# A conditional 1x1 convolution with residual: loops on three engines, one masked product, transfers two at a time

## The edit

GpSimd, VectorE and ScalarE run their main parts as loops in hardware (`Fori`), with slot, quad and bias column picked by registers, as TensorE did before. GpSimd does the two masked products of a quad as one instruction, with the blocks and the mask broadcast. The store is issued within ScalarE's loop. Two semaphores (WAYS) replace the ten of the loads, and two the ten of the stores: load n waits until load n-2 has landed, store n until store n-2 has landed.

```diff
+    WAYS = 2
-        x_in = [sem(f"x_in{k}") for k in range(SLOTS)]
+        x_in = [sem(f"x_in{k}") for k in range(WAYS)]
-        stored = [sem(f"stored{k}") for k in range(SLOTS)]
+        stored = [sem(f"stored{k}") for k in range(WAYS)]
         def sync_program(sp):
             for n in range(EIGHTS):
+                if n >= WAYS:
+                    sp.wait_ge(x_in[n % WAYS], 16 * (n // WAYS))
                 if n >= SLOTS:
-                    sp.wait_ge(stored[n % SLOTS], 16 * (n // SLOTS))
+                    sp.wait_ge(stored[n % WAYS], 16 * ((n - SLOTS) // WAYS + 2))
...
-                    sp.dma_start(slot(n), x_eights[n]).then_inc(x_in[n % SLOTS], 16)
+                    sp.dma_start(slot(n), x_eights[n]).then_inc(x_in[n % WAYS], 16)
...
-            def stage_blocks(g):
-                if g >= PAIR:
-                    pool.wait_ge(multiplied, g - PAIR + 1)
-                for u in range(2):
-                    last = nc.gpsimd.tensor_scalar(staged_blocks[:, g % PAIR, :, :, u, :].rearrange("p a e q -> p (a e) q"),
-                                                   blocks[:, g, :, :, :].rearrange("p a e q -> p (a e) q"),
-                                                   sample_mask[:, u:u + 1], None, ALU.mult)
-                last.then_inc(blocks_staged, 1)
+            def stage_x(j, k):
+                nc.gpsimd.tensor_copy(staged_x[:, j, :, :].rearrange("p r h -> p (r h)"),
+                                      ring[:, bass.ds(k, 1), j, :, :].rearrange("p n r h -> p (n r h)")).then_inc(x_staged, 1)
+
+            def stage_blocks(j, g):
+                nc.gpsimd.tensor_tensor(staged_blocks[:, j, :, :, :, :].rearrange("p a e u q -> p (a e) u q"),
+                                        blocks[:, bass.ds(g, 1), :, :, :].rearrange("p n a e q -> p (n a e) q").unsqueeze(2)
+                                        .to_broadcast([P, 4, 2, Q]),
+                                        sample_mask[:].unsqueeze(1).unsqueeze(3).to_broadcast([P, 4, 2, Q]),
+                                        ALU.mult).then_inc(blocks_staged, 1)
...
-            for g in range(PAIR, QUADS):
-                if g == SOON:
-                    pool.wait_ge(blocks_ready, 2)
-                stage_blocks(g)
-                stage_x(g)
+            pool.wait_ge(x_in[1], 16)
+            for j in range(2):
+                pool.wait_ge(multiplied, j + 1)
+                stage_blocks(j, 2 + j)
+                stage_x(j, 1)
+            pool.wait_ge(blocks_ready, 2)
+            with pool.Fori(0, EIGHTS // WAYS - 1) as m:
+                for e in range(WAYS):
+                    pool.wait_ge(x_in[e], 16 * m + 2 * 16)
+                    for j in range(2):
+                        pool.wait_ge(multiplied, 2 * WAYS * m + 2 * WAYS + 2 * e + j - PAIR + 1)
+                        stage_blocks(j, 2 * WAYS * m + 2 * WAYS + 2 * e + j)
+                        stage_x(j, (WAYS * m + WAYS + e) % SLOTS)
...
-            for n in range(EIGHTS):
-                for g in range(2 * n, 2 * n + 2):
-                    act.wait_ge(multiplied, g + 1)
+
+            def evict(n):
+                for j in range(2):
+                    act.wait_ge(multiplied, 2 * n + j + 1)
                     for i in range(2):
-                        last = nc.scalar.activation(place(g, i, 1 - i), out_row(g, i, 1 - i), ACT.Identity,
-                                                    bias=bias_mixed[half(1 - i), 1, g:g + 1])
+                        last = nc.scalar.activation(ring[half(i), bass.ds(n % SLOTS, 1), j, 1 - i, :].rearrange("p n h -> p (n h)"),
+                                                    out_row(j, i, 1 - i), ACT.Identity,
+                                                    bias=bias_mixed[half(1 - i), 1, bass.ds(2 * n + j, 1)])
                     last.then_inc(crossed_free, 1)
+
+            def store(n, e):
                 act.wait_ge(straight_free, 2 * n + 2 + 2)
                 act.wait_ge(crossed_free, 2 * n + 2 + 2)
-                act.dma_start(out_eights[n], slot(n)).then_inc(stored[n % SLOTS], 16)
+                act.dma_start(out_eights[bass.ds(n, 1)].rearrange("n p j h -> p (n j) h"),
+                              ring[:, bass.ds(n % SLOTS, 1), :, :, :].rearrange("p n j r h -> p (n j) (r h)")).then_inc(stored[e], 16)
+
+            for e in range(WAYS):
+                act.wait_ge(bias_ready, 1).then_inc(stored[e], 16)
+            with act.Fori(0, EIGHTS // WAYS) as m:
+                for e in range(WAYS):
+                    n = WAYS * m + e
+                    evict(n)
+                    act.wait_ge(stored[e], 16 * m + 16)
+                    store(n, e)
...
-            for g in range(QUADS):
-                dve.wait_ge(multiplied, g + 1)
-                for i in range(2):
-                    last = nc.vector.tensor_scalar(place(g, i, i), out_row(g, i, i), bias_mixed[half(i), 0, g:g + 1], None,
-                                                   ALU.add)
-                last.then_inc(straight_free, 1)
+            with dve.Fori(0, EIGHTS) as m:
+                for j in range(2):
+                    dve.wait_ge(multiplied, 2 * m + j + 1)
+                    for i in range(2):
+                        last = nc.vector.tensor_scalar(ring[half(i), bass.ds(m % SLOTS, 1), j, i, :].rearrange("p n h -> p (n h)"),
+                                                       out_row(j, i, i), bias_mixed[half(i), 0, bass.ds(2 * m + j, 1)], None,
+                                                       ALU.add)
+                    last.then_inc(straight_free, 1)
```

More of the change, by code:

```diff
@@ L160, in gpsimd_program @@
             last.then_inc(bias_widened, 1)
[L162 to L166, removed]
-                if g >= PAIR:
-                    pool.wait_ge(multiplied, g - PAIR + 1)
-                nc.gpsimd.tensor_copy(staged_x[:, g % PAIR, :, :], ring[:, g // 2 % SLOTS, g % 2, :, :]).then_inc(x_staged, 1)
-            def stage_blocks(g):
-                if g >= PAIR:
-                    pool.wait_ge(multiplied, g - PAIR + 1)
-                for u in range(2):
-                    last = nc.gpsimd.tensor_scalar(staged_blocks[:, g % PAIR, :, :, u, :].rearrange("p a e q -> p (a e) q"),
-                                                   blocks[:, g, :, :, :].rearrange("p a e q -> p (a e) q"),
-                                                   sample_mask[:, u:u + 1], None, ALU.mult)
-                last.then_inc(blocks_staged, 1)
+            def stage_x(j, k):
+                nc.gpsimd.tensor_copy(staged_x[:, j, :, :].rearrange("p r h -> p (r h)"),
+                                      ring[:, bass.ds(k, 1), j, :, :].rearrange("p n r h -> p (n r h)")).then_inc(x_staged, 1)
@@ L181, in gpsimd_program @@
             pool.wait_ge(att_blocked, 1)
-            for g in range(PAIR):
-                stage_x(g)
+            pool.wait_ge(first_quad_in, 16)
+            stage_x(0, 0)
+            pool.wait_ge(x_in[0], 16)
+            stage_x(1, 0)
             pool.wait_ge(samples_ready, 1)
             pool.wait_ge(blocks_ready, 1)
-            for g in range(PAIR):
-                stage_blocks(g)
-            for g in range(PAIR, QUADS):
-                if g == SOON:
-                    pool.wait_ge(blocks_ready, 2)
-                stage_blocks(g)
-                stage_x(g)
+            for j in range(2):
+                stage_blocks(j, j)
@@ L213, in scalar_program @@
             act.wait_ge(bias_ready, 1).then_inc(crossed_free, PAIR)
-            for n in range(EIGHTS):
-                for g in range(2 * n, 2 * n + 2):
-                    act.wait_ge(multiplied, g + 1)
+            def evict(n):
+                for j in range(2):
+                    act.wait_ge(multiplied, 2 * n + j + 1)
                     for i in range(2):
-                        last = nc.scalar.activation(place(g, i, 1 - i), out_row(g, i, 1 - i), ACT.Identity,
-                                                    bias=bias_mixed[half(1 - i), 1, g:g + 1])
+                        last = nc.scalar.activation(ring[half(i), bass.ds(n % SLOTS, 1), j, 1 - i, :].rearrange("p n h -> p (n h)"),
+                                                    out_row(j, i, 1 - i), ACT.Identity,
+                                                    bias=bias_mixed[half(1 - i), 1, bass.ds(2 * n + j, 1)])
                     last.then_inc(crossed_free, 1)
+            def store(n, e):
                 act.wait_ge(straight_free, 2 * n + 2 + 2)
                 act.wait_ge(crossed_free, 2 * n + 2 + 2)
-                act.dma_start(out_eights[n], slot(n)).then_inc(stored[n % SLOTS], 16)
-            for n in range(EIGHTS - SLOTS, EIGHTS):
-                act.wait_ge(stored[n % SLOTS], 16 * (n // SLOTS + 1))
+                act.dma_start(out_eights[bass.ds(n, 1)].rearrange("n p j h -> p (n j) h"),
[8 more added lines that the diff above has]
+                    store(n, e)
+            for e in range(WAYS):
```

(1 more changed line is left out.)

## The program it belongs to

```python
# x (128, 64, 1024), cond (128, 128), weight (8, 64, 64, 1), all fp32
h = gelu(cond @ W0 + b0)
h = gelu(h @ W1 + b1)
att = softmax(h @ W2 + b2)                          # (128, 8)
agg_w = einsum('bk,koi->boi', att, weight[..., 0])  # one 64x64 matrix for each sample
agg_b = att @ bias_k
out = x + einsum('boi,bih->boh', agg_w, x) + agg_b[:, :, None]
```

## Where the time went without the edit

| | before |
|---|---|
| time, median of 3 (lowest, highest) | 164.72 us (164.36, 164.76) |
| the profiled execution: its time, its span | 164.92 us, 163.4 us |
| PE / DVE / ACT / POOL busy | 75% / 59% / 46% / 61% |
| moved, mean rate | 67.47 MB, 413 GB/s |
| TensorE's mean granted clock | 0.908 |

### Profiler output for the unedited kernel

One profiled execution on the slowest core, in us unless ns is written; L12 is line 12 of the kernel. 1 busy time (PEld: TensorE's weight loads), 2 busy tenths in 40 slices (PEclk: granted clock), 3 DMA queues, 4 the chain that ended last, 5 costly groups with the idle time before them and its releaser, 6 DMA issues.

```text
span 163.4 us, 1633 instructions
## 1 busy us (share of the span) xinstructions
PE 122.7 (75%) x562; PEld 60.9 (37%) x562; DVE 95.7 (59%) x88; ACT 74.5 (46%) x70; POOL 99.1 (61%) x104
## 2 busy tenths in 40 slices
PE   0469304999999999999999999999999999200000
PEld 0246202444444454444545444444545454000000
DVE  2016992077776677776777766777767777600000
ACT  0350000066765666655676655767556666500000
POOL 1016208088888788888888887888888883000000
PEclk9999955699999999999999999999999999955555
DMA  5999999999999999999999999999999999999995
GB/s 167 398 392 423 423 425 421 417 423 421 425 431 427 425 429 427 425 423 427 431 425 429 427 423 429 431 423 429 431 421 429 433 421 429 431 423 429 431 425 213
DMA packets 9465, 67.47 MB, mean 413 GB/s; under 512 B 756, under 2 KB 1270, under 8 KB 1270
## 3 DMA queue, kind: packets, MB, share of 16 engines
q1 hardware_dynamic: 4656, 33.63, 49.8%
q10 hardware_dynamic: 4806, 33.82, 49.1%
HBM read 33.89 MB, written 33.55 MB: 413 GB/s over the span
## 4 chain that ended last, share of the span: by engine, by line
PE 73%; DVE 7%; DMA 3%; POOL 2%; ACT 1%; issue 1%; DVEq 0%; POOLq 0%
PE psum L345 69%; DMA cond_sb<-in_cond_dram 3%; DVE blocks L270 2%; DVE blocks L273 2%; DVE ring L286 2%; POOL staged_blocks L175 2%; PE psum L329 1%; ACT L209 1%; PE psum L315 1%; PE psum L303 0%; PE psum L299 0%; PE psum L297 0%; PE psum L301 0%; DVE blocks L279 0%; PE psum L310 0%
## 5 line engine op out<-in xcount | busy, mean ns | idle before, releaser
L345 PE MATMUL psum<-staged_x,staged_blocks 64*128 64x512 f32 x512 | 113.0, 601 | 9.1 <-POOL staged_blocks L175 9.1
L286 DVE TENSOR_SCALAR ring<-psum,bias_mixed 64x1024 f32<-64x1024 f32 x64 | 82.1, 1283 | 34.9 <-PE psum L345 34.4
L219 ACT ACTIVATE ring<-psum,bias_mixed 64x1024 f32<-64x1024 f32 x64 | 71.0, 1110 | 59.6 <-PE psum L345 59.2
L345 PEld LDWEIGHTS psum<-staged_x,staged_blocks 64*128 64x128 f32 x512 | 54.2, 190 | 67.7 <-issue 67.7
L169 POOL COPY staged_x<-ring 128x2048 f32<-128x2048 f32 x32 | 60.4, 1889 | 2.1 <-DVE att_blocks L254 2.1
L175 POOL TENSOR_SCALAR staged_blocks<-blocks,sample_mask 128x128 f32<-128x128 f32 x64 | 39.1, 623 | 24.6 <-PE psum L345 17.8
L158 POOL COPY bias_wide<-bias_sets 8x128 f32<-8x128 f32 x2 | 0.5, 281 | 9.6 <-DMA bias_sets<-in_L_cond_bias_k_dram 9.6
L293 PE MATMUL psum<-identity,cond_sb 128*128 128x128 f32 x1 | 0.5, 477 | 6.3 <-DMA cond_sb<-in_cond_dram 6.3
L329 PE MATMUL psum<-wsets,att_blocks 32*128 32x256 f32 x32 | 4.1, 631 | 0.0
L270 DVE STREAM_TRANSPOSE blocks<-psum 128x1024 f32<-128x1024 f32 x2 | 3.7, 1910 | 0.2 <-PE psum L329 0.2
L273 DVE STREAM_TRANSPOSE blocks<-psum 128x1024 f32<-128x1024 f32 x2 | 3.6, 1865 | 0.0
(11 more groups left out here) (31 smaller groups left out, 12.6 us busy)
## 6 DMA issues: line engine op xcount, KB each, us to landing
out_dram<-ring ACTq DMA_DIRECT2D x16, 2048.0 KB, 26.4
ring<-in_x_dram SPq DMA_DIRECT2D x15, 2048.0 KB, 23.2
ring<-in_x_dram SPq DMA_DIRECT2D x2, 1024.0 KB, 6.3
wsets<-in_L_cond_weight_dram ACTq DMA_DIRECT2D x1, 128.0 KB, 8.5
cond_sb<-in_cond_dram ACTq DMA_DIRECT2D x1, 64.0 KB, 5.5
w_sb<-in_L_cond_W_dram SPq DMA_DIRECT2D x1, 64.0 KB
w_sb<-in_L_cond_W_dram ACTq DMA_DIRECT2D x1, 64.0 KB
b_sb<-in_L_cond_b_dram ACTq DMA_DIRECT2D x2, 0.5 KB
```

The lines of the kernel that those rows point to most:

```text
L219: last = nc.scalar.activation(place(g, i, 1 - i), out_row(g, i, 1 - i), ACT.Identity, bias=bias_mixed[half(1 - i), 1, g:g + 1])
L286: last = nc.vector.tensor_scalar(place(g, i, i), out_row(g, i, i), bias_mixed[half(i), 0, g:g + 1], None, ALU.add)
L345: last = nc.tensor.matmul(psum[:, k * H + b * BANK:k * H + (b + 1) * BANK], staged_blocks[half(i), p, ri, :, :, :].rearrange("p e u q -> p ...
```

## Expected

Transfers bound the kernel before, with a backlog of about four stores. Last store at 164 us plus 7 us: span 170 to 171, time about 172; 1 us for pace gives 173 us, 8 in 10 between 167.5 and 179.5.

## Timing with the edit

Run time went up by 5.1%.

| | before | after |
|---|---|---|
| time, median | 164.76 us (5 runs) | 173.18 us (5 runs, 172.06 to 173.78) |
| ratio | | 1.0511, 95% interval 1.0486 to 1.0535 |
| the profiled execution: its time, its span | 164.92, 163.4 us | 173.01, 171.5 us |
| DMA mean rate | 413 GB/s | 393 GB/s |
| GpSimd busy | 99.1 us | 80.8 us |

The change makes the kernel 8.4 us slower.

The account below looks back on a forecast made before the run.

Parts of the forecast that it names:

- Bounded by the transfers, with a backlog of stores at the end: Kernel before: transfers at 426 GB/s set the time and end 20 us after the last store issue, about four stores' backlog.
- Compute is held back while loads and stores share the rate, then it is too slow for the rest: ScalarE's evictions wait behind store n-2; compute stands at eight 9 instead of about 12 when loads end, six eights remaining.
- Eight 10 leaves at 129 us, the last store is issued at 164, the span is 170 to 171: End of kernel: after eight 10, five more at 6.93 us bring the last store, which needs 7 us more.
- The 12 us: Predicted time from load 15's issue at 102.4 us to its landing at 114, leaving 49 us of stores.
- store 6 was to free ScalarE at 118 us: ScalarE's wait: store 6 lands at about 118 us and frees ScalarE, and eight 10 leaves at 129.
- Add 1 us for the pace, since GpSimd has 0.37 us to spare in a quad: GpSimd's quad of 3.44 us: the merged product may win some back, registers take some; 1 us added to the time.
- The loops on ScalarE and VectorE fit into their idle time: Loops on these two engines were expected to fit into idle time; no separate time was added for them.
- the sum: From load 15's landing at 114 us through the remaining eights to the last store: span 170 to 171, time about 172.
- The term of 1 us: The 1 us added for the pace, on account of GpSimd's 0.37 us left in a quad and register work.

## Review

### Why the prediction was right, and where a step of it was off

The forecast was 173.0 us, slower, and 173.18 us was measured. The main cause of the outcome is the one it named: ScalarE must wait until store n-2 has landed before it issues store n, and its next evictions stand behind that wait. That wait alone, added to the kernel before, made it 170.54 us against 164.85. The changed kernel with the stores freed took 165.23 us, though all its loops, the merged product and the cap on the loads stayed. Stores and eights are counted from 0 here.

- "Bounded by the transfers, with a backlog of stores at the end": right. Before, the rate was 426 to 428 GB/s from 90 to 150 us, and the last store was issued at 142.7 us in a span of 163.4. After, it was 347 GB/s from 130 to 150 us and 299 from there. The Trainium skill, in "DMA: Bandwidth & Descriptors", section "Where 436 GB/s comes from", gives 435 GB/s for the fabric on the SBUF side and about 358 for the HBM side of a core, and expects the latter to bind. The measurement decides, and it is near the first: loads and stores together ran at 428 GB/s between HBM and SBUF on this one busy core.
- "Compute is held back while loads and stores share the rate, then it is too slow for the rest": right. There was a store every 9.9 us up to 122.5 us and every 6.87 us behind 137.6 us, with 4.9 us of transfer each. That the place of the wait does it, and not the two stores under way, was shown by issuing the stores from SyncE, still two at a time: 165.64 us. With the wait left in ScalarE's stream but for store n-3, it was 164.96 us.
- "Eight 10 leaves at 129 us, the last store is issued at 164, the span is 170 to 171": measured 128.7, 165.1 and 171.5 us. But the way there held errors that cancelled, and that part of the agreement is luck. The last load was taken to land after 12 us, at 114; it was issued at 105.3 and, at 19.6 us to its landing, was in at 124.9. The 12 us was the shortest landing in a row of minimum, median and maximum; this load shared the rate with stores, and in the kernel before it took 23.0 us. Then store 6 was to free ScalarE at 118 us with eight 10 not yet computed, so that 11 us more were counted until it left. Store 6 had landed by 112.5, and ScalarE was freed at 122.5, by store 7; but TensorE was done with eight 10 at 122.8, and it left 6.3 us after the release.
- "Add 1 us for the pace, since GpSimd has 0.37 us to spare in a quad": wrong, this cost did not appear. The merged product took 0.61 us where the two had taken 1.18, and the 0.99 us that GpSimd then stood idle holds its register work too. An eight took 6.87 us in place of 6.93, and with the stores freed TensorE ran its 512 matmuls without a pause.
- "The loops on ScalarE and VectorE fit into their idle time": right with the stores freed, where the three loops, the merged product and the cap on the loads cost 0.4 us together. It failed for ScalarE under the store cap: with ScalarE's loop written out and all else as changed, the kernel took 170.27 us, 2.9 less.
- TensorE's clock was missing from the sum, a term of 1.7 us in the trace. After a pause of 3.02 us, which ended at 125.8 us, TensorE's granted clock fell to half (0.50) within 1 us and stayed there to 130 us, in the very stretch where compute sets the end. Its 160 matmuls from there on took 36.30 us, against 34.62 without ScalarE's loop, where the clock stayed full. Two such falls earlier (32 matmuls in 8.54 and 8.83 us in place of 7.14) cost nothing, as the transfers were the limit there. The term of 1 us stood in for this one by chance. The Trainium skill, in "TensorE: Matmul & The Clock Gate", section "What's actually happening", describes the clock as gated by how busy the engine has recently been; by that, pauses made by a wait can cost more than their length. The trace agrees for this pause, with the 1.7 us above, but pauses of much the same length were followed by full clock, one of 2.87 us in the same trace.

How ScalarE's loop makes its 2.9 us under the cap is shown only in part. Between the two traces with and without the loop (spans 171.5 and 168.1 us), 1.7 of the 3.4 us is the clock, and 1.6 us was there before: TensorE resumed at 125.81 us against 124.20. With the cap, the time from a store's issue to the next eviction was 0.74 or 0.96 us with the loop and 0.43 us without, and the first store already was 0.7 us later (38.95 against 38.27 us). Why the clock fell at that place isn't settled. The pause ahead of it was 3.02 us with the loop and 2.64 to 2.79 us in the three kernels with the same cap and no loop on ScalarE (the kernel before with the store wait, the same with the load cap too, and the changed one with ScalarE's loop written out), but in each of those three the clock fell at another place behind pauses of 1.88 to 2.75 us. There is one trace of each kernel, so that the fall comes at that place in every execution isn't shown either; of the kernel before with both caps, which has no such loop, one of five executions took 172.65 us, and whether its clock fell there isn't known. The cap of two on the loads cost nothing beside the one on the stores (170.49 us with both, 170.54 with the latter alone).

### What to carry to other kernels

A wait that throttles an engine's stores also throttles whatever stands behind it in that engine's stream; put it on an engine that has nothing else to do. A kernel limited by transfers can still need its backlog: work out how much compute is left when the loads end and only stores remain, for there the balance between compute and transfers is another one. The number of stores under way that fills the rate (two were enough) and the number that keeps compute ahead (three, with the wait in ScalarE's stream) are different questions. A busy share that falls need not pay: GpSimd's busy time went from 99.1 to 80.8 us, and the kernel gained nothing by it even with the stores freed (80.9 us busy, 165.23 us in all), as the transfers set the time there.

### What the runs showed of the hardware

- TensorE's 32 matmuls of an eight took 7.14 us at full clock behind a pause and 8.5 to 8.8 us where the granted clock of the stretch was 0.81 to 0.84. In the five kernels in which ScalarE itself waits for store n-2 or n-3, ten such falls came behind pauses of 1.9 to 3.4 us, and twelve other pauses, of 2.1 to 3.2 us, were followed by 32 matmuls at full clock. The length of the pause alone doesn't tell which it will be.
- Two stores of 2 MB under way kept the transfers at 427 GB/s from 130 to 150 us, behind the last load, when SyncE issued them.
- One GpSimd product of 256 elements a partition with a broadcast mask took 0.61 us; two products of 128 with a scalar for each partition took 1.18 us.
- A store addressed by registers was issued in 0.39 us, one with constants in 0.38; 0.06 and 0.03 us of register work stood ahead of it.
